# The place of the output row's sum among VectorE's work in a fused two-layer graph network

**Profile.** How to read it: one execution, slowest core, us unless ns; L and a number is a source line. 1 busy time by engine, 2 the same in 40 slices (tenths; PEclk the granted TensorE clock), 3 DMA queues, 4 the chain that set the end, 5 groups by cost and what they waited for, 6 DMA issues and landing times.

```text
span 3220.1 us, 54895 instructions
## 1 busy us (share of the span) xinstructions
PE 3111.1 (97%) x21348; PEld 2695.0 (84%) x21348; DVE 2432.3 (76%) x3263; ACT 2158.6 (67%) x2265; POOL 1631.9 (51%) x758
## 2 busy tenths in 40 slices
PE   2899999999999999999999999999999999999998
PEld 1788888888888888888888888888888888888887
DVE  7999999999999999999996955455444555455444
ACT  6899999989998999999896534444443434444443
POOL 3999999999999999999993000000000000000000
PEclk9999999999999999999999999999999999999999
DMA  7889898988888889988886855555555555555553
GB/s 271 215 232 235 234 235 229 240 232 226 229 233 231 245 229 237 235 235 231 233 226 159 302 199 200 200 194 194 190 198 208 197 199 201 200 193 192 190 199 121
DMA packets 532573, 696.29 MB, mean 216 GB/s; under 512 B 416688, under 2 KB 466288, under 8 KB 466288
## 3 DMA queue, kind: packets, MB, share of 16 engines
q1 hardware_dynamic: 532336, 692.97, 72.3%
HBM read 575.28 MB, written 16.94 MB: 184 GB/s over the span
## 4 chain that ended last, share of the span: by engine, by line
PE 85%; DVE 10%; ACT 2%; POOL 1%; issue 1%; DMA 1%; SPq 0%; DVEq 0%; POOLq 0%; ACTq 0%
PE acc L706 35%; PE absent L1096 14%; PE absent L1102 14%; PE absent L1099 14%; PE turned L680 7%; DVE absent L561 4%; DVE pe_lo L588 2%; PE turned L1075 2%; DVE edges_lo L990 1%; POOL logits L416 1%; DVE rest L975 1%; DMA logits<-in_x 1%; DVE support L982 0%; ACT logits L435 0%; ACT x_parts L452 0%
## 5 line engine op out<-in xcount | busy, mean ns | idle before, releaser
L416 POOL TENSOR_TENSOR logits<-logits,scores 128x2048 f32<-128x2048 f32 x256 | 1171.0, 4575 | 128.7 <-ACT logits L435 83.1
L990 DVE TENSOR_TENSOR edges_lo<-edges,edges_hi 128x1024 fp32r<-128x1024 f32 x512 | 627.7, 1226 | 678.1 <-ACT edges_hi L914 677.9
L914 ACT ACTIVATE edges_hi<-edges 128x1024 fp32r<-128x1024 f32 x512 | 541.0, 1060 | 801.5 <-PE absent L1102 801.5
L706 PE MATMUL acc<-x_parts,pe_hi 128*128 128x256 f16 x5120 | 854.8, 273 | 0.0
L1096 PE MATMUL absent<-edges_hi,support 128*128 128x512 f32 x2048 | 800.1, 391 | 1.0 <-DVE support L982 0.9
L1099 PE MATMUL absent<-edges_lo,support 128*128 128x512 f32 x2048 | 796.8, 389 | 0.0
L1102 PE MATMUL absent<-edges_hi,support 128*128 128x512 f32 x2048 | 796.8, 389 | 0.0
L706 PE MATMUL acc<-x_parts,pe_lo 128*128 128x256 f16 x2560 | 698.8, 273 | 0.0
L879 POOL MEMSET passed<- 128x1 f16 x240 | 24.6, 103 | 1301.9 <-DMA edges<-in_adj_turned 1301.9
L561 DVE TENSOR_SCALAR absent<-logits 128x2048 f32<-128x2048 f32 x256 | 585.8, 2288 | 7.6 <-issue 0.2
L569 DVE CUSTOM_DVE_ANT_0 logits<-logits,absent 128x2048 f32<-128x2048 f32 x256 | 584.6, 2283 | 0.2
(11 more groups left out here) (92 smaller groups left out, 2323.3 us busy)
## 6 DMA issues: line engine op xcount, KB each, us to landing
logits<-in_adj SPq DMA_DIRECT2D x256, 1024.0 KB, 5.5
edges<-in_adj_turned SPq DMA_DIRECT2D x256, 1024.0 KB, 4.6
rest<-y_rows SPq DMA_DIRECT2D x32, 520.0 KB, 5.5
y_rows<-y SPq DMA_DIRECT2D x64, 130.0 KB, 3.1
logits<-in_x SPq DMA_DIRECT2D x4, 2048.0 KB, 17.0
y<-in_x SPq DMA_DIRECT2D x64, 128.0 KB, 2.6
out<-rest SPq DMA_DIRECT2D x16, 512.0 KB, 3.0
scores<-scores_row SPq DMA_DIRECT2D x4, 1024.0 KB, 7.6
```

What stands on the lines that cost most here:

```text
L416: pool.tensor_tensor(chunk(o + 1, k, 2), chunk(o, k, 2), scores[:, k * GROUP:(k + 2) * GROUP], ALU.mult).then_inc(scaled, 1)
L706: mm = pe.matmul(acc[off % 2][:, 0:D], weights[:, tile], x_parts[:, j, part, :], start=(j == 0 and weights is hi and part == 0), stop=(j = ...
L914: act.activation(high[:, k % RING, :], edges[:, c % PLACES, k % 2 * GROUP:(k % 2 + 1) * GROUP], ACT.Copy).then_inc(hi_ready, 1)
L990: dve.tensor_tensor(low[:, k % RING, :], edges[:, k // 2 % PLACES, k % 2 * GROUP:(k % 2 + 1) * GROUP], high[:, k % RING, :].bitcast(F32), ...
```

**Old kernel.**

| | before |
|---|---|
| time, median of 3 | 3220.93 us (3220.66 to 3221.93) |
| profiled execution, own time | 3221.88 us |
| its span | 3220.1 us |
| PE busy | 3111.1 us, 97% |
| DVE busy | 2432.3 us, 76% |
| ACT busy | 2158.6 us, 67% |
| POOL busy | 1631.9 us, 51% |

**Computes.**

```python
# layer 1
scores  = inputs @ H_v
logits  = where(adj != 0, adj * scores[None, :], lowest)
e       = where(adj != 0, exp(logits - max(logits, axis=1)), 0)
weights = e / sum(e, axis=1)
x = layernorm(x + weights @ inputs)
# layer 2
A_hat   = adj + eye
d       = sum(A_hat, axis=1) ** -0.5
x = layernorm(x + relu((d[:, None] * A_hat * d[None, :]) @ (x @ W.T)))
```

**Change tried.** Stage 3 of the previous block's closing, the sum of its output row, moves from place 0 of step 3 to place 1 of step 3: DVE's order in that step was mark, sum, low part, mask, and becomes mark, low part, mask, sum. Nothing else changes.

```diff
     TAIL_STEPS = 5
-    TAIL = {(1, 0): (0,), (1, 1): (1,), (2, 1): (2,), (3, 0): (3,), (4, 1): (4,), (5, 0): (5,)}
+    TAIL = {(1, 0): (0,), (1, 1): (1,), (2, 1): (2,), (3, 1): (3,), (4, 1): (4,), (5, 0): (5,)}
```

**After the run.** Run time went down by 0.74%.

| | before | changed |
|---|---|---|
| time, median | 3221.43 us (4 runs) | 3198.00 us (4 runs, 3196.91 to 3198.06) |
| ratio | | 0.9926, 95% interval 0.9913 to 0.9938 |
| span of the profiled execution | 3220.1 us | 3195.1 us |
| a block of layer 1, around 1020 us | 26.04 us | 25.64 us |

The kernel became 23.4 us faster, against 6.4 us forecast. The last low part of layer 1 starts at 1724.5 us where it started at 1749.7 us, 25.2 us earlier, and the span is 25.0 us shorter: all of it was won in layer 1.

A forecast was written before the change was run, and what follows sets the result against it. In layer 1 PE and DVE were taken as nearly full, a block's loss limited to DVE's 0.17 us idle time. A gain of 0.11 us over about 62 blocks, 7 us, gave 3214.5 us, between 3208.5 and 3222.

The forecast's parts named there:

- PE waited once a block for this low part: Layer 1, step 6: PE waits once a block for DVE's low part, 20.7 us over 42 waits, 0.49 us each.
- the low part would come 0.2 us earlier: DVE, marking to low part of step 6: 2.58 us becomes 2.38 us, so PE's transposes start at 1019.5, not 1019.7.
- the sum would cost 0.22 to 0.28 us more in its new place: DVE behind the maximum: the 0.39 us sum, partly hidden in a gap, adds 0.22 to 0.28 us before step 7's low part.
- PE's following transposes could come only 0.11 us earlier: PE after step 7's low part: transposes at about 1023.27 instead of 1023.38, 0.11 us a block, not 0.2 us.
- the 0.17 us for which DVE waits for ACT is all that a block can lose: Layer 1, DVE: all but the 0.17 us wait for ACT's high part is back-to-back work, capping a block's gain.
- layer 2 stays as it is: Layer 2: the change acts in layer 1 alone, so layer 2 was forecast to stay unchanged.
- The way to the other side: New place: sum costs its full 0.39 us, DVE work grows 0.2 us a block, 3223 us; chance of slower 0.08.

**Why the prediction was too small.**

Forecast were 6.4 us less, measured 23.4 us. The main cause of the gain: the sum, 0.39 us of DVE time a block, stood between the marking and the low part of step 6, on the loop that set the length of a block, and the change took it out. With the sum put behind that low part but still ahead of the mask the kernel took the same 3198.1 us. Cut from 256 to 16 columns (the product of the other 240 left out, 0.25 us less) the sum gave 15.9 us, 0.26 us a block, in its old place and nothing in its new one.

As the traces read, the loop runs over DVE's low part of step 6, PE's transposes of step 7, ACT's operations from the high part of step 7 to its sum of the next piece of `adj`, three POOL operations, and DVE's mask and marking, back to the low part of step 6. Its last leg, from the marking to the low part, went from 2.59 to 2.19 us, the other legs, 23.45 us in all, stayed within 0.01 us, and the block went from 26.04 to 25.64 us. Over some 62 blocks 0.40 us make 24.8 us; 23.4 us were measured.

- That PE waited once a block for this low part, 0.49 us each, and that the change would shorten the wait: right. The 20.7 us of it from 400 to 1500 us went down to 0.2 us.
- That the low part would come 0.2 us earlier (2.58 us from marking to low part with the sum, against 2.38 us from maximum to low part without): this term was mis-sized, and the first to fail. It came 0.39 us earlier, as 2.19 us now lie between the two. The 2.38 us taken for the bare time held a wait for ACT, whose high part ended at 1021.81 us, 0.04 us before the low part's start; where the sum stood ahead of the mask, the same two operations were 2.21 us apart.
- That the sum would cost 0.22 to 0.28 us more in its new place: 0.22 us, right as a number, as it filled that wait. But it was set against a gain of 0.2 us, not 0.39 us, so the low part of step 7 came out 0.05 us late in the forecast; it starts 0.17 us earlier after the marking (5.93 us for 6.10 us).
- That PE's following transposes could come only 0.11 us earlier: from the marking they start after 7.29 us (1000.98 to 1008.27) instead of 7.63 us (1015.75 to 1023.38), 0.34 us earlier: PE's work before them came 0.40 us earlier, and they waited some 0.06 us for the low part of step 7.
- That the 0.17 us for which DVE waits for ACT is all that a block can lose, as everything else is DVE work back to back: wrong. The block became 0.40 us shorter without any work taken away. DVE had 15.2 us of idle time ahead of its low parts from 400 to 1500 us, of which the table of waits named only 7.5 us; in the changed kernel 4.0 us are left. The gap ahead of the low part of step 7 took up half of the sum.
- That layer 2 stays as it is: right, as told by the last low part of layer 1, 25.2 us earlier, beside a span 25.0 us shorter.
- The way to the other side, the sum costing 0.39 us in its new place and 3223 us in all, did not happen: there it costs nothing that the time shows. Cut to 16 of its 256 columns (0.14 us instead of 0.39 us) in the new place it left the time at 3197.7 us; cut in the old place it gave 3205.8 us, 0.26 us a block, the whole 0.25 us that was cut. This pair is the strongest evidence that the place on the loop decides, and not DVE's total work.

The Trainium skill ("Perfetto Trace Analysis", section "Optimization Strategy") advises to look, on the engine that one optimizes for, for the gaps and for what ends each. The trace agrees that it pays here: on DVE the gap that the forecast took for work was 0.17 us long (2.38 for 2.21 us) and ended with ACT's high part.

Two more kernels bear on which loop it is. Another loop shares this last leg but leaves POOL out and goes from ACT's high part of step 0 straight to the low part of step 0 on DVE. With the two statistics stages moved to DVE behind that low part, 0.47 us on that loop, the block grew by only 0.10 us (3203.6 us in all): first they filled two waits on it, 0.18 us for ACT and 0.15 us for POOL. So that loop had some 0.33 us to spare. With two of ACT's operations swapped in the kernel before, so that POOL got its input later, the stretch from ACT's high part of step 7 over POOL to DVE's mask grew from 18.41 to 18.98 us, and the kernel took 3258.6 us, 0.60 us more a block.

What stays open: no run made a POOL operation shorter, so that the loop runs over POOL is read from the traces and agrees with the two runs just told; no run was made to test it. And PE is busy for 1097.1 of the 1100 us from 400 to 1500 us after the change, DVE for 1087.6 us. This does not show that PE sets the block: it was as busy in the kernel with the statistics moved, whose block is 0.10 us longer. Eight groups of matmuls at 2.62 us and five of transposes at 0.87 us make 25.31 us, an estimate of a block in which PE is never held. That PE alone would be the limit just below the loop was not tested.

**What to carry to other kernels.**

Where engines hand work round, look for loops that come back to the same operation one period later. That the legs of a loop add up to the period says nothing, as those of any loop do. Ask of each hand-over on it whether the next operation starts at once or waits for something off the loop; the loop without such a wait sets the period, and the others have as much to spare as they hold of waits. An operation on it that releases nothing costs its full length, and behind the releasing operation it may cost nothing. Take the bare time of an operation from the shortest start-to-start distance in the trace, not from a convenient neighbour: one that is 0.1 to 0.2 us longer than its like holds a wait that the table of waits may not name.

**What the runs showed of the hardware.**

- A DVE operation's successor starts before its reported end when nothing holds it: the low part at 1003.17 us, while the marking (1000.98, 2.28 us long) ends at 1003.26 us. The Trainium skill ("VectorE: DVE Perf Modes", section "The DRAIN you can't avoid") says that the next operation waits for the pipe to empty, and that one that is not held starts earlier; with the reported end as the measure the trace shows 0.09 us of overlap.
- The sum of 256 columns from PSUM took 0.39 us from its start to the next one's, that of 16 columns 0.14 us: 0.25 us for 240 columns, so 1.04 ns per column and, worked out from these, some 0.12 us that do not depend on the size.
